# Spare identity products ahead of each gathered group, and the node update's additions moved off GpSimd

## The edit

Ahead of each gathered group TensorE multiplies the identity three times into unused columns of the group's PSUM bank, twelve times ahead of the second layer's first group; nothing reads the results. The wait for the bank moves ahead of them. In `sparse_products` GpSimd's two additions to `X` go: TensorE adds `X` to the dense product with an identity product and ScalarE copies the sum back into `X`, in a second, separate eviction. The addition of the first expert stage's bias row (`beta`) to `X` is done by VectorE in that stage, in its first and last rounds. In `O1` the gate product goes one group later and ScalarE's copy ahead of the `lhs` copy.

```diff
+SPARE = 3
+SPARE_FIRST = 12
...
+            def spare_products(self, n, bank):
+
+                for _ in range(n):
+                    if self.with_edges:
+                        nc.tensor.matmul(self.ps[bank][:, 3 * P:4 * P], ident[:], ident[:], start=True, stop=True)
+                    else:
+                        nc.tensor.matmul(self.ps[bank][:, 2 * P:4 * P], ident[:], w_nodes[:, 0, :], start=True, stop=True)
+
             def products(self, pe, o):
                 r, h, e = o % self.GR, o % HR, o % ER
+                if o >= 2:
+                    pe.wait_ge(self.added, o - 1)
+                if o < self.gathers:
+                    self.spare_products(SPARE_FIRST if o == 0 and not self.with_edges else SPARE, o % 2)
                 pe.wait_ge(self.hot_ready, o + 1)
...
+                            if shift is not None and (first or last):
+                                part = s + (BU if last else 0)
+                                for t in range(part * T // (2 * BU), (part + 1) * T // (2 * BU)):
+                                    nc.vector.tensor_tensor(X[:, t, :], X[:, t, :], shift, ALU.add)
...
-                        if x := at(5):
-                            t, s = x
-                            hold_tile(pool, "pool", S["dense_in"], t)
-                            nc.gpsimd.tensor_tensor(tile_of(X, t), tile_of(X, t), HD[:, s, 0:D], ALU.add).then_inc(S["x_added"], 1)
-                        if x := at(0):
-                            t, s = x
-                            wait_tile(pool, S["x_ready"], t, TU)
-                            nc.gpsimd.tensor_tensor(XB[:, s, :], tile_of(X, t), FFN_B, ALU.add).then_inc(S["xb_ready"], 1)
-
-                    tile_steps(pool, step, 5, peeled=2)
+
+                    tile_steps(pool, step, 1, peeled=2)
...
-                            nc.scalar.activation(HD[:, s, :], ps_d[:], ACT.Copy).then_inc(S["dense_in"], 1)
+                            nc.scalar.activation(HD[:, s, :], ps_d[:, D:2 * D], ACT.Copy)
+                            nc.scalar.activation(tile_of(X, t), ps_d[:, 0:D], ACT.Copy).then_inc(S["dense_in"], 1)
...
-                                last = nc.tensor.matmul(ps_d[:], nT[:, s, k, :], w_dense[:, k, :], start=(k == 0), stop=(k == K2 - 1))
-                            last.then_inc(S["dense"], 1)
+                                nc.tensor.matmul(ps_d[:], nT[:, s, k, :], w_dense[:, k, :], start=(k == 0), stop=False)
+                            nc.tensor.matmul(ps_d[:, 0:D], ident[:], tile_of(X, t), start=False, stop=True).then_inc(S["dense"], 1)
...
-                            wait_tile(dve, S["xb_ready"], t)
-                            nc.vector.scalar_tensor_tensor(tile_of(X, t), H[:, s, :], y_norm.inverse(s), XB[:, s, :],
+                            nc.vector.scalar_tensor_tensor(tile_of(X, t), H[:, s, :], y_norm.inverse(s), tile_of(X, t),
...
+                if x := at(4):
+                    t, s = x
+                    wait_tile(act, S["n_turned"], t)
+                    nc.scalar.activation(self.nT[:].rearrange("p k n -> p (k n)"), self.ps_n[:, 0:D], ACT.Copy).then_inc(S["nT_ready"], 1)
                 if x := at(0):
                     t, s = x
                     sums_in()
                     wait_tile(act, S["turned"], t, TU)
                     nc.scalar.activation(self.lhs[:, s, :, :], sumT[:, 0:K2, ds(node_tile(t) * P, P)], ACT.Copy).then_inc(S["lhs_ready"], 1)
-                if x := at(4):
-                    t, s = x
-                    wait_tile(act, S["n_turned"], t)
-                    nc.scalar.activation(self.nT[:].rearrange("p k n -> p (k n)"), self.ps_n[:, 0:D], ACT.Copy).then_inc(S["nT_ready"], 1)
...
                 group(1)
+                group(2)
                 if x := at(4):
                     t, s = x
                     wait_tile(pe, S["nT_ready"], t)
@@ -2250,8 +2259,7 @@
                     for k in range(K2):
                         last = nc.tensor.matmul(self.ps_g[:, 0:E1], self.nT[:, k, :], gate_w1[:, k, :], start=(k == 0), stop=(k == K2 - 1))
                     last.then_inc(S["logits"], 1)
-                for q in range(2, 4):
-                    group(q)
+                group(3)
...
-        experts("e0", E0, F0, NB0, a["L0_ffn_w1"], b1_cols0, a["L0_ffn_w2"], a["L0_ffn_b2"], ACT.Relu, b2_home=NR)
+        experts("e0", E0, F0, NB0, a["L0_ffn_w1"], b1_cols0, a["L0_ffn_w2"], a["L0_ffn_b2"], ACT.Relu, b2_home=NR, shift=FFN_B)
```

More of the change, by code:

```diff
@@ L761, in products @@
                     pe.wait_ge(self.gathered[r], (o // self.GR + 1) * 16 * GC)
-                if o >= 2:
-                    pe.wait_ge(self.added, o - 1)
                 if o < NS:
@@ L1761, in wait, with experts @@
                 eng.wait_ge(self.loaded, 32 * self.E)
-        def experts(tag, E, F, NB, w1, b1_cols, w2, b2, func, on_chip=None, b2_home=None):
+        def experts(tag, E, F, NB, w1, b1_cols, w2, b2, func, on_chip=None, b2_home=None, shift=None):
             FJ = F // P
@@ L2024, in sparse_products @@
             with ExitStack() as c:
-                H, XB, N3 = (NR[:, k * TU:(k + 1) * TU, :] for k in range(3))
+                H, N3 = (NR[:, k * TU:(k + 1) * TU, :] for k in range(2))
                 nT = sb("m0nT", [P, TU, K2, P], F32, c)
-                HD = sb("m0HD", [P, TU, 2 * D], F32, c)
+                HD = sb("m0HD", [P, TU, D], F32, c)
                 WK = sb("m0WK", [P, TU, D], F32, c)
@@ L2036, in sparse_products @@
                 mixer = Mix("m0", c, NB0)
-                S = {n: sem("M0" + n) for n in ("xb_ready", "centred", "x_ready", "mean_ready", "n_ready", "turned", "nT_ready", "dense",
-                                                "dense_in", "x_added", "max8", "replaced", "sparse", "w_in", "summed")}
+                S = {n: sem("M0" + n) for n in ("centred", "x_ready", "mean_ready", "n_ready", "turned", "nT_ready", "dense",
+                                                "dense_in", "max8", "replaced", "sparse", "w_in", "summed")}
                 hs_stores = Stores("M0")
@@ L2147, in largest @@
                                 hold(dve, "dve", S["replaced"], t * 4 + r)
-                            nc.vector.max(v8[:, s, :], HD[:, s, D:2 * D] if r == 0 else WK[:, s, :]).then_inc(S["max8"], 1)
+                            nc.vector.max(v8[:, s, :], HD[:, s, :] if r == 0 else WK[:, s, :]).then_inc(S["max8"], 1)
                     def strike(x, r):
@@ L2154, in strike @@
                             hold(dve, "dve", S["max8"], t * 4 + r + 1)
-                            nc.vector.match_replace(WK[:, s, :], v8[:, s, :], HD[:, s, D:2 * D] if r == 0 else WK[:, s, :],
+                            nc.vector.match_replace(WK[:, s, :], v8[:, s, :], HD[:, s, :] if r == 0 else WK[:, s, :],
                                                     STRUCK).then_inc(S["replaced"], 1)
@@ L2200, in step @@
                             dve.wait_ge(S["replaced"], t5 * 4 + 4)
-                            nc.vector.scalar_tensor_tensor(WK[:, s5, :], WK[:, s5, :], STRUCK, HD[:, s5, D:2 * D],
+                            nc.vector.scalar_tensor_tensor(WK[:, s5, :], WK[:, s5, :], STRUCK, HD[:, s5, :],
                                                            ALU.is_equal, ALU.mult).then_inc(S["sparse"], 1)
```

## The computation

```python
# layer 0: messages over edges, node MLP, then top-2 of 16 experts (256 -> 512 -> 256)
msg_in = jnp.concatenate([nodes[senders], edges], axis=-1)
agg = segment_sum(msg_in @ W_message, receivers)
h = _layer_norm(relu(agg) + nodes, ...)
x = x + _layer_norm(nodes + _relu_mlp_skip(h, ...), ...)
...
y = n + moe                                   # n = _layernorm(x)
x = x + ((y - mu) / sqrt(var + EPS) * gamma + beta)
# layer 1: the 32 largest of 256 per row, mean over neighbours, then top-2 of 8 experts
n = _layernorm(x)
h_sparse = _maxk(n @ W_neigh, 32)
x = x + n @ W_self + segment_sum(h_sparse[src], dst) / maximum(deg, 1)
...
```

## The kernel as it stood

| | |
|---|---|
| time, median of 3 | 1534.58 us (1533.52 to 1540.13) |
| profiled execution | 1528.83 us, span 1527.1 us |
| mean granted clock | 0.85 |
| busy PE / PEld | 1132.8 us (74%) / 971.8 us (64%) |
| busy DVE / ACT / POOL | 824.0 (54%) / 436.1 (29%) / 780.2 us (51%) |

### One profiled run, no edit

The page is one execution under the profiler, slowest core; times in us unless marked ns, Lnnn a source line. Parts: engine busy times, 40 slices in busy tenths (PEclk is TensorE's granted clock), DMA queues, the critical chain, the costliest instruction groups (busy, mean ns, idle before and its releaser), DMA issues. The chain is left out here.

```text
span 1527.1 us, 29049 instructions
## 1 busy us (share of the span) xinstructions
PE 1132.8 (74%) x7329; PEld 971.8 (64%) x7330; DVE 824.0 (54%) x2672; ACT 436.1 (29%) x1387; POOL 780.2 (51%) x868
## 2 busy tenths in 40 slices
PE   1488878888996459999993756738888984699800
PEld 1477877887886349999992323327667874599700
DVE  7456788788665441111112899937775235634344
ACT  3201112121221223444443534340001011355433
POOL 5677777776000032222225887447667770445375
PEclk9978999899997579999996798955689885799955
DMA  5644455545121039999993222143334343134365
GB/s 182 166 128 132 127 138 135 134 134 135 43 52 46 7 119 350 348 352 351 351 345 109 76 82 73 48 150 110 100 95 119 116 121 127 63 119 129 113 177 154
DMA packets 191244, 223.61 MB, mean 146 GB/s; under 512 B 69906, under 2 KB 152996, under 8 KB 190874
## 3 DMA queue, kind: packets, MB, share of 16 engines
q1 hardware_dynamic: 156674, 132.93, 26.8%
q0 software_dynamic: 32064, 87.29, 20.2%
q10 hardware_dynamic: 2392, 2.06, 0.6%
HBM read 190.48 MB, written 32.04 MB: 146 GB/s over the span
## 5 line engine op out<-in xcount | busy, mean ns | idle before, releaser
L751 POOL DMA_INDIRECT O0G<-n_rows,src_tab x260 | 256.8, 988 | 90.0 <-issue 86.6
L751 POOL DMA_INDIRECT O1G<-sparse_rows,src_tab x188 | 179.8, 956 | 85.7 <-issue 70.7
L768 PE MATMUL O0ps_sums<-O0OH,O0G 128*128 128x80 f32 x1040 | 138.7, 290 | 46.0 <-DMA O0G<-n_rows,src_tab 41.1
L768 PEld LDWEIGHTS O0ps_sums<-O0OH,O0G 128*128 128x128 f32 x1040 | 131.3, 205 | 55.3 <-issue 47.2
L1836 POOL DMA_INDIRECT e0xs<-token_rows,e0idx x64 | 60.3, 941 | 194.6 <-ACT e0idx L1905 193.2
L1957 DVE TENSOR_TENSOR e0ys<-e0ps_y,NR 128x256 f32<-128x256 f32 x64 | 27.2, 424 | 228.4 <-PE e0ps_y L1876 228.4
L768 PEld LDWEIGHTS O1ps_sums<-O1OH,O1G 128*128 128x128 f32 x752 | 119.5, 246 | 18.0 <-issue 13.8
L768 PE MATMUL O1ps_sums<-O1OH,O1G 128*128 128x80 f32 x752 | 121.0, 330 | 12.4 <-issue 6.8
L1862 PE MATMUL e0ps_h<-e0xT,e0W 128*128 128x128 f32 x1024 | 127.7, 279 | 2.3 <-DMA e0W<-in_L_ffn_w 2.3
L1862 PEld LDWEIGHTS e0ps_h<-e0xT,e0W 128*128 128x128 f32 x1024 | 122.2, 196 | 2.6 <-DMA e0W<-in_L_ffn_w 2.6
L1876 PE MATMUL e0ps_y<-e0W,e0hidT 128*128 128x256 f32 x512 | 121.0, 379 | 0.0
(11 more groups left out here) (369 smaller groups left out, 2494.6 us busy)
## 6 DMA issues: line engine op xcount, KB each, us to landing
e0W<-in_L_ffn_w SPq DMA_DIRECT2D x128, 512.0 KB, 5.9
O0EA<-in_edge_attr SPq DMA_DIRECT2D x97, 128.0 KB, 2.7
expert_out<-e0ys SPq DMA_DIRECT2D x64, 128.0 KB, 5.2
expert_out<-e1ys SPq DMA_DIRECT2D x56, 128.0 KB, 1.9
O0G<-n_rows,src_tab POOLq DMA_INDIRECT x260, 3.0
e1W_all<-in_L_ffn_w SPq DMA_DIRECT2D x16, 256.0 KB, 5.9
n_rows<-NR SPq DMA_DIRECT2D x5, 640.0 KB, 3.3
token_rows<-O0N SPq DMA_DIRECT2D x25, 128.0 KB, 2.7
```

Of the source, the lines that this page charges most:

```text
L751: pool.indirect_dma_start(out=self.G[:, s, k, :], out_offset=None, in_=self.rows_dram, in_offset=bass.IndirectOffsetOnAxis(ap=src_tab[:, g ...
L768: last = nc.tensor.matmul(self.ps[o % 2][0:rows.shape[1], half * P:half * P + WINDOW], rows, self.OH[:, h, k, 0:WINDOW], start=(k == 0), s ...
```

## Measured

The edit cost 0.77% of the run time.

The kernel got slower: 1543.50 us (1542.22 to 1555.05, 10 runs) against 1532.87 (1529.21 to 1540.13, 10 runs) for the kernel before, both medians. The ratio of the mean times is 1.0077, with a 95% interval of 1.0054 to 1.0100. The forecast was 1529 us.

What follows compares the result with a forecast made beforehand. The prediction had GpSimd pacing the first layer, VectorE bounding the sparse stage and TensorE's room limiting the second layer's second stretch. Terms +3 - 5 - 3 = -5 gave 1529 us, range 1512 to 1552.

Steps and rivals of the forecast that it cites:

- 3 lost in the first layer: First layer's gathered groups: 49 us of spares about fill TensorE's idle time while GpSimd sets the pace; 3 us lost.
- 5 gained in the sparse stage: Sparse stage, bound by VectorE: less contention after GpSimd drops two adds, 0.2 us per tile over 25 tiles; 5 us gained.
- 3 gained in the second layer: Second layer: 10 us lost in its second stretch against credits of 5 and 8 us; net 3 us gained.
- The price of the spares: Second layer: 1.42 us per group of spares, 72 us for 47 groups with the first twelve.
- 10 us more: Second layer's second stretch: 130 us of TensorE work at full clock plus 43 of spares is 173, above 163 us.
- No lag carried out of the slow start (5): Second layer's first stretch, at clock 0.50 before: no lag carried on from it, a credit of 5 us.
- The tail at a higher clock with the earlier copy (8): Second layer's last 26 us: higher clock than 0.50 and an earlier copy for the gate product, a credit of 8 us.
- The other side that the prediction named: Both layers: spares saturate TensorE, groups come late; 10 and 15 us lost, 5 gained, 1555 us; slower given 0.30.

## Looking back

### Why the prediction was wrong

The forecast was a gain of 5 us from three terms: 3 lost in the first layer, 5 gained in the sparse stage, 3 gained in the second layer. The first two came out nearly as forecast. The third had the wrong sign, and it decides the result.

**Main cause.** The spare products of the second layer take TensorE's time in line, ahead of the group's products, where TensorE has too little idle time. Without any spare the changed kernel takes 1524.7 us; with spares ahead of groups 17 to 46 of the second layer alone 1539.9; with all of them 1543.5. The layer's gathers, first to last, take 248.5, 266.3 and 272.6 us. Three spares hold a group back by 1.29 us, and GpSimd, which gathers four groups ahead, waits 41.1 us for TensorE instead of 14.9 in the kernel before. With six spares instead of three ahead of each of groups 17 to 46 the kernel takes 1586.6 us: 43 more (35.0 between the profiled spans) for 39 us of added products. The price of the spares was forecast nearly right, 72 us for the layer and 78.7 measured; the room for them was not.

**First layer: forecast 3 us lost, too little to see.** The reason given was that 49 us of spares are about the 46 us that TensorE idles ahead of its group products. They filled only part of it, and a higher clock paid for the rest. Between 50 and 375 us, the changed kernel without spares:

```profile
50.00:375.00 325.00, 273.67 (x2216) 259.17 (x2217) 236.07 (x747) 52.58 (x164) 248.18 (x253) 0.91 0.51 136
```

With all spares 372 instructions more are busy 55.2 us there, but TensorE's busy time is 293.5 us at a clock of 0.97, only 19.9 us more, since the group products took 278 ns instead of 301. GpSimd gets through as many instructions (253 and 252), nearly all of them gathers. TensorE's idle time ahead of the group products is 38.7 us in this stretch without spares and 25.7 with them. Over the whole stage, the idle time ahead of the group products that a gather ended is 41.1 us in the kernel before, 31.3 in the changed one without spares and 12.3 with them. The first expert stage starts at 560.7 us with all spares, 561.0 without any and 558.9 before, and with spares in the first layer alone the kernel takes 1523.9 us, no more than without any.

**Sparse stage: forecast 5 us gained, 6.6 measured.** With all spares out the other edits leave a kernel 8.7 us faster than before. VectorE is busy 114.2 of 125 us there before and 114.1 after, but gets through 438 instructions instead of 422. The reason given, less contention with GpSimd, is borne out by what changed and what did not in the same 125 us of the stage. MAX8 before, and then the changed kernel:

```profile
L2148 DVE MAX8 m0v<-m0WK 128x8 f32<-128x256 f32 x58 | 24.4, 421 | 3.3 <-DVE myrs L688 3.3
```

```profile
L2157 DVE MAX8 m0v<-m0WK 128x8 f32<-128x256 f32 x60 | 25.3, 422 | 3.5 <-DVE myrs L690 3.5
...
L2189 DVE SCALAR_TENSOR_TENSOR NR<-NR,mymv,ln_rows 128x256 f32<-128x256 f32 x20 | 10.8, 539 | 0.0
L2209 DVE SCALAR_TENSOR_TENSOR m0WK<-m0WK,m0HD 128x256 f32<-128x256 f32 x20 | 10.6, 529 | 0.7
L2196 DVE SCALAR_TENSOR_TENSOR X<-NR,myrs,X 128x256 f32 (+1 forms) x20 | 9.3, 467 | 0.0
```

The two-input operations fell from 613 to 539, from 689 to 529 and from 499 to 467 ns, 0.27 us a tile together, and 25 tiles give 6.6; MAX8, with one large input, stayed (421 and 422 ns). The Trainium skill, in SBUF — State Buffer, section "Who interferes with whom", says that a VectorE instruction with two SBUF inputs contends with a GpSimd instruction that reads SBUF, and that one with at most one SBUF input does not, outside the modes that use two ports. With that rule the trace agrees: GpSimd was busy 98.7 us of these 125 before and 67.6 after. The stage's edits were not run one by one, so the share of each is read from these rows only. The additions moved to the first expert stage cost nothing, as forecast (256.5 and 256.4 us).

**Second layer: forecast 3 us gained, 23.9 lost between the profiled gathers.** It had three steps.

- *The late stretch, "10 us more".* The forecast set 130 us of TensorE's own work at full clock and 43 of spares against a stretch of 163 us. This is the step that failed first: it took all of TensorE's idle time there as room for spares. The stretch without spares, cut at the last gather, is 157 us, and the same sum would make 138.1 x 0.90 + 43 = 167 of it. With the spares of groups 17 to 46 alone it was 174: TensorE was busy 163.2 us, near the sum, but 10.8 stayed idle, 10.3 of them in waits for VectorE's one-hots at other places in its order. Of the 18.9 us idle without spares only 8.3 stood ahead of the group products. These spares lengthened the layer's gathers by 17.8 us, not 10.
- *"No lag carried out of the slow start (5)".* The clock there did rise, from 0.52 to 0.84, but there was no lag to win back: 69 gathers were issued in the first 92 us with or without it, for GpSimd's gathers set the pace. With spares ahead of groups 0 to 16 alone TensorE's group products and counts took 24.9 us less in these 92 us and the spares 30.9, the gathers took 6.1 us more, and the kernel took 1531.6 us, 6.8 more than without spares. This credit was a debit. The twelve spares ahead of the first group alone lifted the clock only to 0.58 and moved nothing (1524.7 us).
- *"The tail at a higher clock with the earlier copy (8)".* From the last gather to the next expert stage it took 59.6 us before and 59.1 after, though the first 25 of them ran at 0.70 instead of 0.50; and with all edits but no spares 59.3. The credit of 8 was 0.5.

The Trainium skill, in TensorE: Matmul & The Clock Gate, in its section on why this matters for a kernel, advises keeping TensorE busy so that the clock does not drop. The clock part of it is in these traces (0.50 to 0.52 at the second layer's start without spares, 0.84 with them). The time is not: in the second layer a clock bought with products that nobody needs gave back less than they took.

The other side that the prediction named, spares that saturate TensorE in both layers with 10 and 15 us lost and 5 gained, had the second layer's mechanism right and the first layer's wrong. Its 1555 us were too high because the spares cost 18.8 us and not 25, nothing of it in the first layer, and the other edits gained 8.7.

### What to carry to other kernels

Filler work on TensorE is paid for out of the idle time at the very place where it stands in the engine's order, and out of what a higher clock takes off the other work. So read the idle time ahead of those instructions and what ended it, not the idle share of the stretch. In the late part of the second layer that was 8.3 of 18.9 us, against 39 us of spares, and the time grew by 15 us. In the first layer it was 38.7 us in the changed kernel without spares, against some 49 us of them, and the group products went from 301 to 278 ns: nothing was lost. A higher mean clock (0.85 to 0.894 here) is no gain in itself; ask first which engine sets the pace while the clock is low.

### What the hardware showed that was not expected

- Twelve products of 128x256 in a row ahead of the first group did not keep the clock up: 0.81 while they ran, 0.50 some 20 us later, and 0.58 over the first 92 us of the gathers. Three ahead of each group on top of them held it at 0.84.
- The first layer's spares raised the clock between 50 and 375 us from 0.91 (0.93 in the kernel before) to 0.97 and the second layer's from 0.52 to 0.84 and, late, from 0.90 to 0.94, and no run shows a stage that became faster for it.
- The spare costs add up within the second layer's gathers: 6.1 us for the spares of groups 0 to 16 and 17.8 for the later ones, and 24.1 for all (248.5 to 272.6). The medians of the times add up only roughly, 6.8 and 15.2 beside 18.8 us.
